# Full attention: the diagonal's sums with four weight columns in column groups, and turned to token rows in a second job

**Trace summary.** One profiled execution on the slowest core, in us unless ns is written; L12 is line 12 of the kernel. 1 busy time (PEld: TensorE's weight loads), 2 busy tenths in 40 slices (PEclk: granted clock), 3 DMA queues, 4 the chain that ended last, 5 costly groups with the idle time before them and its releaser, 6 DMA issues. The chain is left out here.

```text
span 4184.4 us, 61280 instructions
## 1 busy us (share of the span) xinstructions
PE 3328.6 (80%) x22648; PEld 1688.7 (40%) x22649; DVE 2690.6 (64%) x4527; ACT 2261.0 (54%) x4791; POOL 702.1 (17%) x696
## 2 busy tenths in 40 slices
PE   7549999999999999964878888749995997544385
PEld 6224333444334343333443434323334775333253
DVE  1528889888888889956777777424442333246386
ACT  1138989898889889952556555613332331211143
POOL 1220111111111111120000000024430001102654
PEclk7559999999999999986999998969997798766698
DMA  2041001111010010021000000143323122440112
GB/s 46 1 110 28 21 21 29 31 34 36 21 31 21 21 31 21 21 53 44 9 8 9 10 8 10 36 106 73 78 55 99 35 47 46 122 94 23 31 33 60
DMA packets 114675, 168.46 MB, mean 40 GB/s; under 512 B 67635, under 2 KB 92596, under 8 KB 106444
## 3 DMA queue, kind: packets, MB, share of 16 engines
q1 hardware_dynamic: 99764, 153.24, 16.2%
q0 software_dynamic: 5248, 5.71, 0.5%
q10 hardware_dynamic: 9393, 5.88, 0.5%
HBM read 86.55 MB, written 40.19 MB: 30 GB/s over the span
## 5 line engine op out<-in xcount | busy, mean ns | idle before, releaser
L1003 DVE TENSOR_REDUCE att_NM<-att_ring 121x1 f32<-121x1024 f32 x1088 | 1259.1, 1214 | 187.1 <-PE att_ring L850 185.9
L924 ACT ACTIVATE att_ring<-att_ring,att_NM 121x1024 f32<-121x1024 f32 x1088 | 1184.3, 1089 | 176.4 <-DVE att_NM L1003 170.7
L848 PE MATMUL att_ring<-att_q,att_k 64*121 64x512 f32 x2176 | 1182.9, 652 | 58.0 <-ACT att_ring L924 29.3
L850 PE MATMUL att_ring<-att_q,att_k 64*121 64x512 f32 x2176 | 1183.0, 652 | 0.0
L848 PEld LDWEIGHTS att_ring<-att_q,att_k 64*121 64x121 f32 x2176 | 354.1, 189 | 750.1 <-ACT att_ring L924 529.4
L1377 ACT ACTIVATE gqa_PT<-gqa_ring 121x484 f32<-121x484 f32 (+3 forms) x912 | 359.4, 450 | 199.6 <-PE gqa_ring L1304 132.6
L1421 DVE TENSOR_REDUCE gqa_NM<-gqa_ring 121x1 f32<-121x484 f32 (+1 forms) x720 | 375.0, 578 | 120.6 <-PE gqa_ring L1281 80.1
L850 PEld LDWEIGHTS att_ring<-att_q,att_k 64*121 64x121 f32 x2176 | 354.2, 189 | 0.0
L1304 PE MATMUL gqa_ring<-gqa_QS,gqa_KS 128*121 128x484 bf16 (+3 forms) x912 | 271.3, 328 | 35.9 <-ACT gqa_PT L1377 23.1
L1281 PE MATMUL gqa_ring<-gqa_KS,gqa_QS 128*121 128x484 bf16 (+1 forms) x720 | 253.5, 377 | 41.2 <-ACT gqa_PT L1377 19.1
L1761 DVE TENSOR_TENSOR moe_hh<-moe_sg,moe_p 128x484 f32<-128x484 f32 x204 | 134.3, 658 | 201.4 <-ACT moe_sg L1698 201.4
(11 more groups left out here) (444 smaller groups left out, 5140.4 us busy)
## 6 DMA issues: line engine op xcount, KB each, us to landing
moe_xw<-route_weights SPq DMA_DIRECT2D x17, 968.0 KB, 7.2
att_k<-att_k SPq DMA_DIRECT2D x32, 512.2 KB, 6.4
att_q<-att_q SPq DMA_DIRECT2D x32, 512.2 KB, 8.3
n_T<-h SPq DMA_DIRECT2D x40, 192.0 KB, 4.1
by_freq<-stu_Yf SPq DMA_DIRECT2D x32, 160.0 KB
stu_YT<-by_freq SPq DMA_DIRECT2D x8, 640.0 KB, 5.6
moe_fs<-x_moe SPq DMA_DIRECT2D x4, 1028.5 KB, 10.4
sel_X<-in_x SPq DMA_DIRECT2D x4, 1024.0 KB
```

The source lines that it names most:

```text
L848: nc.tensor.matmul(to[0:TT, 0:512], lo[0:64, par, TT * t:TT * t + TT], mlo[0:64, par, CK * ck:CK * ck + 512], start=True, stop=True)
L850: nc.tensor.matmul(to[0:TT, 512:1024], hi[64:128, par, TT * t:TT * t + TT], mhi[64:128, par, CK * ck + 512:CK * ck + 1024], start=True, st ...
L924: nc.scalar.activation(to[0:TT, :], to[0:TT, :], ACT.Exp, bias=NM[0:TT, turn % 2, g, ck:ck + 1], accum_out=SS[0:TT, turn % 2, g, ck:ck + 1 ...
L1003: nc.vector.tensor_reduce(NM[0:TT, turn % 2, g, ck:ck + 1], slot("score", turn, n)[0:TT, :], AX.X, ALU.max, negate=True).then_inc(S["max_r ...
```

**Starting point.**

| What | Value |
|---|---|
| Median of three runs | 4198.61 us (4191.21 to 4204.34) |
| The profiled execution | 4186.22 us, its span 4184.4 us |
| Attention stage, from the first maximum to the last | 316 to 1818 us |
| TensorE matmuls in the whole span | 3328.6 us, 80% |
| VectorE | 2690.6 us, 64% |
| ScalarE | 2261.0 us, 54% |
| GpSimd | 702.1 us, 17% |

**Task.**

```python
qkv = x @ Wqkv + bqkv
q, k, v = jnp.reshape(qkv, (3, b, n, d, h))
score = jnp.einsum('bnqh,btqh->bnth', q, k) * d ** (-0.5)
attn = jax.nn.softmax(score, axis=1)
av = jnp.einsum('bnnh,bnqh->bnqh', attn, v)
out = av.reshape(b, n, d * h) @ W0 + b0
```

**Patch.** The seventeen tiles are split: 16 tiles (4 x 484 columns of tokens) go to a new first job, the last one to the fifth VW job.

The first job (after score 42) makes weights and moving data change places. The weights are now `halves`, widened to four columns with zeros in the last two, and then `ql`, widened to four columns with zeros in the first two; `pr` and the keys stream through, 484 columns (four tiles) at a time, one group for each of four column groups of the array, to PSUM partitions 0, 32, 64 and 96. The second four matmuls add onto the first. So four rows of a group hold the diagonal of two heads and the last query's scores of two heads, with tokens along the columns. ScalarE copies 100 rows of 484 columns to a new tile `diag`. The second job (after score 46) transposes `diag` in four pieces of 100 x 121 and ScalarE takes Dg and NM's third column out of the result, 32 columns each. No job follows score 50 any more.

The last tile's two matmuls keep the old form and are written into the second bank of the fifth VW job's slot; that job now waits for the products of its turn, and ScalarE copies its two results after the VW copy. VectorE clears `ql` once at the start. GpSimd's products of the next turn still wait for the last diagonal job, which is now that after score 46.

```diff
-        ql = r.sb("ql", [128, 2])
+        ql = r.sb("ql", [128, 4])
+        diag = r.sb("diag", [128, 4 * TT])
-        halves = r.sb("halves", [128, 2])
+        halves = r.sb("halves", [128, 4])
-        GD = [(0, 6), (6, 6), (12, 5)]
-        NVW, NPR, NDL = len(GV), 6, len(GD)
+        DW = 4 * TT
+        NVW, NPR, NDL = len(GV), 6, 2
...
-                    nc.gpsimd.tensor_tensor(ql[:, :], halves[:, :], q[:, par, N - 1:N].to_broadcast((128, 2)), ALU.mult).then_inc(S["prod_ready"], 1)
+                    nc.gpsimd.tensor_tensor(ql[:, 2:4], halves[:, 0:2], q[:, par, N - 1:N].to_broadcast((128, 2)), ALU.mult).then_inc(S["prod_ready"], 1)
...
+                        if j == NVW - 1:
+                            pe.wait_ge(S["prod_ready"], 2 * (turn + 1))
+                            rest = slice(TT * (NT - 1), TT * NT)
+                            nc.tensor.matmul(pP[0:TT, 512:514], pr[:, rest], halves[:, 0:2], start=True, stop=True)
+                            ins = nc.tensor.matmul(pP[0:TT, 514:516], k[:, par, rest], ql[:, 2:4], start=True, stop=True)
                         ins.then_inc(S["side_done"], 1)
...
+                    elif j == DL:
+                        pe.wait_ge(S["prod_ready"], 2 * (turn + 1))
+                        for g in range(4):
+                            nc.tensor.matmul(pP[32 * g:32 * g + 4, 0:DW], halves[:, :], pr[:, DW * g:DW * g + DW], start=True, stop=False)
+                        for g in range(4):
+                            ins = nc.tensor.matmul(pP[32 * g:32 * g + 4, 0:DW], ql[:, :], k[:, par, DW * g:DW * g + DW], start=False, stop=True)
+                        ins.then_inc(S["side_done"], 1)
                     else:
-                        pe.wait_ge(S["prod_ready"], 2 * (turn + 1))
-                        t0, nt = GD[j - DL]
-                        for t in range(t0, t0 + nt):
-                            nc.tensor.matmul(pP[0:TT, 2 * t:2 * t + 2], pr[:, TT * t:TT * t + TT], halves[:, :], start=True, stop=True)
-                            ins = nc.tensor.matmul(pP[0:TT, 512 + 2 * t:512 + 2 * t + 2], k[:, par, TT * t:TT * t + TT], ql[:, :],
-                                                   start=True, stop=True)
+                        pe.wait_ge(S["side_out"], own(turn, DL))
+                        for i in range(4):
+                            ins = nc.tensor.transpose(pP[0:TT, 128 * i:128 * i + 100], diag[0:100, TT * i:TT * i + TT], eye[0:100, 0:100])
                         ins.then_inc(S["side_done"], 1)
...
+                        if j == NVW - 1:
+                            last = slice(2 * NT - 2, 2 * NT)
+                            nc.scalar.copy(Dg[0:TT, par, last], pP[0:TT, 512:514])
+                            ins = nc.scalar.activation(NM[0:TT, par, last, 2], pP[0:TT, 514:516], ACT.Copy, scale=-1.0)
...
+                    elif j == DL:
+                        nc.scalar.copy(diag[0:100, :], pP[0:100, 0:DW]).then_inc(S["side_out"], 1)
                     else:
-                        t0, nt = GD[j - DL]
-                        here = slice(2 * t0, 2 * t0 + 2 * nt)
-                        nc.scalar.copy(Dg[0:TT, par, here], pP[0:TT, here])
-                        nc.scalar.activation(NM[0:TT, par, here, 2], pP[0:TT, 512 + 2 * t0:512 + 2 * t0 + 2 * nt], ACT.Copy, scale=-1.0).then_inc(S["side_out"], 1)
+                        rows = pP[0:TT, 0:512].rearrange("p (i g x) -> p g i x", g=4, x=32)
+                        by_tile = lambda t: t.rearrange("p (g i h) -> p g i h", g=4, i=4)
+                        nc.scalar.copy(by_tile(Dg[0:TT, par, 0:2 * NT - 2]), rows[:, :, :, 0:2])
+                        nc.scalar.activation(by_tile(NM[0:TT, par, 0:2 * NT - 2, 2]), rows[:, :, :, 2:4], ACT.Copy, scale=-1.0).then_inc(S["side_out"], 1)
...
+                nc.vector.memset(ql[:, :], 0.0).then_inc(S["zeroed_dve"], 1)
```

More of the change, by code:

```diff
@@ L706, in _ @@
                 pool.wait_ge(S["zeroed_pool"], 3)
-                pool.wait_ge(S["zeroed_dve"], 5)
+                pool.wait_ge(S["zeroed_dve"], 6)
                 def products(turn):
@@ L796, in _ @@
                 pe.wait_ge(S["zeroed_pool"], 3)
-                pe.wait_ge(S["zeroed_dve"], 6)
+                pe.wait_ge(S["zeroed_dve"], 7)
                 pe.wait_ge(S["staged"], 80)
@@ L900, in side @@
                             act.wait_ge(S["gathered"], 3 * (turn - 1))
-                        nc.scalar.copy(VW[0:TT, par, t0:t0 + nt, :, :].rearrange("p t h o -> p (t h o)"),
-                                       pP[0:TT, 0:128 * nt]).then_inc(S["side_out"], 1)
+                        ins = nc.scalar.copy(VW[0:TT, par, t0:t0 + nt, :, :].rearrange("p t h o -> p (t h o)"), pP[0:TT, 0:128 * nt])
+                        if j == NVW - 1:
+                            last = slice(2 * NT - 2, 2 * NT)
+                            nc.scalar.copy(Dg[0:TT, par, last], pP[0:TT, 512:514])
+                            ins = nc.scalar.activation(NM[0:TT, par, last, 2], pP[0:TT, 514:516], ACT.Copy, scale=-1.0)
+                        ins.then_inc(S["side_out"], 1)
                     elif j < DL:
@@ L936, in _ @@
                 nc.vector.memset(halves[:, :], 0.0).then_inc(S["zeroed_dve"], 1)
+                nc.vector.memset(ql[:, :], 0.0).then_inc(S["zeroed_dve"], 1)
                 nc.vector.memset(SS[:, :, :, 2], 1.0).then_inc(S["zeroed_dve"], 1)
-                dve.wait_ge(S["zeroed_dve"], 4)
+                dve.wait_ge(S["zeroed_dve"], 5)
                 for h in range(2):
@@ L942, in _ @@
                 nc.vector.memset(xv[64:65, :, PAD:PAD + M3], 1.0).then_inc(S["zeroed_dve"], 1)
-                dve.wait_ge(S["zeroed_dve"], 6)
+                dve.wait_ge(S["zeroed_dve"], 7)
                 dve.wait_ge(S["loaded"], 16 * (1 + 2 * HP))
```

**Estimate beforehand.** VectorE sets the pace and TensorE sometimes fails to feed it. Removing 131.3 us and adding 16 x (1.25 + 0.28 + 0.28) = 29.0 gives -102.3, from the median 4198.6 to 4096 us; range 4080 to 4130.

**After the run.** Change in run time: -2.9%.

The changed kernel takes 4078.07 us, the median of four runs (4074.51 to 4081.05), against 4194.91 for four runs of the kernel before (4188.89 to 4204.34): a ratio of 0.9713, interval 0.9695 to 0.973. The forecast was 4096. The profiled execution took 4077.61 us, span 4075.8.

A forecast was written before the change was run, and what follows sets the result against it.

The forecast's parts named there:

- First new job: After score 42: eight matmuls, four column groups at once, 1.80 us on TensorE, making the next maximum 1.25 us late.
- (b): Rival: the first job's column groups run in series, 6.5 us a turn, gain only 27 us, 4171 us; chance 6%.
- (c): Rival, slower: groups in series and clock at 1.2 GHz for half the first job, 9.76 us a turn, 4223; 3%.
- Second job: After score 46: four transposes hide, but taking one of the ring's four slots costs 0.28 us a turn (0 to 0.66).
- Seventeenth tile: In the fifth VW job, after score 14: four more two-column records make the next score 0.28 us late (0 to 0.5).
- The clock at these jobs: TensorE's clock no longer falls at the diagonal jobs; by the skill's rule on transposes, about 26 us were at risk.
- (a): Rival: the clock still falls once a turn at the new jobs, 1.60 us a turn, 26 us, 4122 us; chance 17%.
- The three jobs cost 131.3 us: Old diagonal jobs in scores 42 to 52: 84 us of work plus 47 us of clock falls, all removed.
- the same gain from the median gives 4096 us: The profiled execution, 4186.2 us, lay 12.4 below the three-run median 4198.6; the gain was taken from that median.
- the sum: Whole kernel: new costs of 1.81 us a turn, 29.0 us over 16 turns, for 131.3 removed: -102.3 us.

The follow-up runs named there:

- Experiments 6 and 7: Changed kernel with the first job's first set of four matmuls issued twice, 4098.69 us; and with four extra matmuls all in the first column group, 4138.26 us.
- experiment 5: Changed kernel with the four transposes of the second job issued twice: 4086.5 us.

**Why the prediction was right or wrong.**

- **First new job: right.** 1.74 us on TensorE for 1.80; the maximum behind is 1.21 late for 1.25. Experiments 6 and 7 settle that the four groups run at once, so rivals (b) and (c) fall.
- **Second job: right**, 0.28 for 0.28, and for the reason given: neither twice the transposes nor the tile's records and copies change it.
- **Seventeenth tile: right in kind**, +0.21 for +0.28.
- **The clock at these jobs: right.** It falls in none of the 16 stretches, so rival (a) fails. The Trainium skill ("TensorE: Matmul & The Clock Gate", Part 4) has transposes not count as activity, by which the prediction put 26 us at risk. This case does not bear that out: with four transposes a turn, and with eight in experiment 5, every stretch reads 1.00.
- **What was wrong: "The three jobs cost 131.3 us", and with it "the same gain from the median gives 4096 us".** The mechanism held, but the clock's part of this term was sized from one execution: 47 us there, 338.0 - 16 x 17.69 = 55 in the mean of four, up to 60, so that the jobs cost 138.9 in the mean. The work's part was well sized: 16 x 5.25 = 84 gone and 24.5 back are 59.5, and 16 x 17.69 less 222.9 are 60.1. The execution read lay below the others because it had less time at the lower clock at the very jobs that the change removes: it lies 8.7 us below the mean of the four spans, and its stretches lie 7.6 below theirs. The forecast carried its distance from the median over as if the change did not touch it.
- **The account.** Against the execution read, the sum was -102.3 and the spans differ by -108.6: the stretches -107.5 for -106.8, the rest -1.1 for the tile's +4.5. Against the mean of the four spans (4193.1) it is -117.3: stretches -115.1, tile +3.4, other places -5.6. Of these, -4.1 lie behind the attention stage, where executions of the kernel before range from 2367.8 to 2376.9, and -1.2 in turns 4, 8 and 12 from score 53 on. Of the 18.2 us by which the kernel lies under the forecast, 3.7 are the base, since the median of three runs was 4198.6 and that of four is 4194.9; the other 14.5 are the larger gain, 116.8 for 102.3.
- **Luck.** That the execution read has the shortest stretches of four is chance. Read from one of the other three (337.4 to 342.8), the same working would have put the gain at 109 to 115 us instead of 102. The changed kernel's profiled executions are single ones too: they lie 0.5 and 6.4 us below the medians of their sets (4077.61 for 4078.07, 4075.96 for 4082.33), though their stretches sum to 222.9 and 222.8.
- **Open.** Why one execution has more falls than another was not tried. The clock still falls elsewhere in the changed kernel: from score 53 to 67, turns 4, 8 and 12 take 22.62, 25.56 and 23.96 us at 1.00, 0.87 and 0.93. In each of these turns TensorE waits twice 2.37 us for VectorE to read a turned image, and the clock falls behind both waits in turn 8, behind one in turn 12 and behind none in turn 4.

**What to carry to other kernels.**

A cost that contains falls of the clock is a spread, not a number: size it over several executions, and before you carry over an offset between the profiled execution and the median, ask whether it sits in the work that the change removes. If two-column matmuls fill TensorE for a while, swap the operands or widen what streams; the zeros alone were worth 1.2%. In this ring a small job costs its slot, about 0.28 us, and stays at that price as long as TensorE has caught up before it starts: space such jobs by that time.

**What the runs showed of the hardware.**

- Sixty-two columns of zeros made the kernel before faster by 1.2% (interval 0.85 to 1.6): the records of a wide job follow each other as closely as those of a two-column one (0.106 against 0.107 us; a stretch with 68 of them takes 17.86 against 17.69), and the clock holds.
- Four weight columns in each of four column groups stream 484 columns in 0.81 us, as long as one such matmul alone (0.80).
- The kernel before varies by 30 us from run to run (4180 to 4211 in 23 runs), the changed one by about 10 (4075 to 4085 in nine). In profiles, the stretches at the diagonal jobs range over 12.4 us before (330.4 to 342.8, four executions) and over 0.2 after (222.8 and 222.9, two).
- Equal waits do not let the clock fall equally: TensorE stands idle for 2.36 to 2.37 us six times at the turning jobs of the changed kernel, and is granted 0.50 behind three of these waits (records of scores 0.85 us apart) and 1.00 behind the other three (0.43).
